# A vision tower with a top-2 mixture of experts: the low parts of a pair of tiles written in the even step instead of the odd one

**Profiler page.** How to read it: one execution, slowest core, us unless ns; L and a number is a source line. 1 busy time by engine, 2 the same in 40 slices (tenths; PEclk the granted TensorE clock), 3 DMA queues, 4 the chain that set the end, 5 groups by cost and what they waited for, 6 DMA issues and landing times.

```text
span 633.6 us, 19476 instructions
## 1 busy us (share of the span) xinstructions
PE 535.5 (85%) x7374; PEld 457.6 (72%) x7375; DVE 335.6 (53%) x784; ACT 280.1 (44%) x521; POOL 360.8 (57%) x549
## 2 busy tenths in 40 slices
PE   5799999999997999968798966205999999999992
PEld 5788887777775787757676755104888988898881
DVE  3434544676764566756555776600555445544551
ACT  0532433677786567655565632103433433333310
POOL 1833756798989226476666647870245544554454
PEclk9999999999999799998988965556999999999997
DMA  8645532857664212031421211322233332343210
GB/s 262 207 141 150 153 107 65 225 157 210 173 177 143 55 49 88 17 90 35 120 60 36 57 23 24 76 48 53 46 51 62 44 51 41 54 56 55 37 14 1
DMA packets 57554, 55.65 MB, mean 88 GB/s; under 512 B 10131, under 2 KB 50337, under 8 KB 57486
## 3 DMA queue, kind: packets, MB, share of 16 engines
q1 hardware_dynamic: 44366, 47.26, 26.2%
q0 software_dynamic: 13120, 7.42, 8.6%
HBM read 29.29 MB, written 26.75 MB: 88 GB/s over the span
## 4 chain that ended last, share of the span: by engine, by line
PE 58%; POOL 14%; ACT 10%; issue 8%; DVE 6%; DMA 3%; SPq 1%; POOLq 0%; DVEq 0%; ACTq 0%
PE psum L680 12%; PE psum L693 11%; ACT ptbuf L1109 6%; PE psum L417 5%; PE psum L452 5%; POOL slots L1311 5%; PE psum L508 4%; PE psum L498 4%; PE psum L534 3%; PE psum L544 2%; POOL xn L1242 2%; PE psum L522 2%; PE psum L666 2%; PE psum L582 1%; DMA lnq<-in_ln 1%
## 5 line engine op out<-in xcount | busy, mean ns | idle before, releaser
L1359 POOL DMA_INDIRECT out<-wq,dest x52 | 80.8, 1554 | 97.8 <-DVE wq L1018 86.0
L824 DVE TENSOR_REDUCE mx<-psum 111x12 f32<-111x1332 f32 x44 | 67.8, 1542 | 51.7 <-PE psum L498 45.8
L1311 POOL DMA_INDIRECT slots<-rows,pos_i x44 | 62.8, 1426 | 16.0 <-issue 16.0
L452 PE MATMUL psum<-xq,wq 128*128 128x222 f16 x528 | 70.4, 265 | 0.0
L1109 ACT ACTIVATE ptbuf<-psum 111x1332 f32<-111x1332 f32 x44 | 56.4, 1281 | 21.7 <-PE psum L522 21.7
L1196 ACT ACTIVATE qkbuf<-psum 128x1536 f32<-128x1536 f32 x26 | 37.7, 1451 | 63.7 <-DVE wq L1008 33.4
L680 PE MATMUL psum<-wq,w1ah 128*128 128x256 f16 x312 | 60.4, 275 | 0.2 <-issue 0.2
L417 PE MATMUL psum<-embbuf 128*111 128x192 f32 x264 | 47.7, 338 | 7.8 <-DMA embbuf<-in_x 7.8
L1189 ACT COPY wq<-psum 128x768 f16<-128x768 f16 x26 | 20.8, 799 | 74.5 <-PE psum L666 74.5
L452 PEld LDWEIGHTS psum<-xq,wq 128*128 128x128 f16 x528 | 48.9, 99 | 6.5 <-issue 3.9
L693 PE MATMUL psum<-w2h,wq 128*128 x312 | 51.2, 246 | 0.0
(11 more groups left out here) (181 smaller groups left out, 1363.3 us busy)
## 6 DMA issues: line engine op xcount, KB each, us to landing
slots<-w2l SPq DMA_DIRECT2D x16, 970.0 KB, 8.0
embbuf<-in_x SPq DMA_DIRECT2D x22, 333.0 KB, 4.3
embbuf<-in_w SPq DMA_DIRECT2D x24, 192.0 KB, 4.3
embbuf<-in_w SPq DMA_DIRECT2D x8, 576.0 KB, 5.2
embbuf<-in_w SPq DMA_DIRECT2D x8, 384.0 KB, 3.5
ptbuf<-slots SPq DMA_DIRECT2D x13, 194.0 KB, 2.4
vtbuf<-slots SPq DMA_DIRECT2D x13, 194.0 KB
rows<-in_wqkv_a SPq DMA_DIRECT2D x2, 480.0 KB
```

The lines of the kernel that those rows point to most:

```text
L452: last = nc.tensor.matmul(ps[:, n * 2 * TT:(n + 1) * 2 * TT], w, xx.rearrange("p b t -> p (b t)"), start=(i == 0), stop=(i == 4))
L824: V.tensor_reduce(slots_of_mx[:, :, 0:MT], s_ps.rearrange("p i (m t) -> p i m t", t=TT), AX, ALU.max, negate=True).then_inc(max_top, 1)
L1311: pool.indirect_dma_start(slots, bass.IndirectOffsetOnAxis(ap=pos_i[0:r, i, t:t + 1], axis=0), rows[0:r, t, :], None, bounds_check=NROWS - ...
L1359: pool.indirect_dma_start(by_token, bass.IndirectOffsetOnAxis(ap=dest[:, p, j:j + 1], axis=0), yg[:, p, j, :], None, bounds_check=last_row ...
```

**Starting point.**

| what | value |
|---|---|
| median of 3 runs | 635.19 us (634.01 to 637.08) |
| profiled execution | 635.47 us, span 633.6 us |
| mean granted TensorE clock | 0.917 |
| busy: TensorE / its weight loads | 535.5 us (85%) / 457.6 us (72%) |
| busy: GpSimd / VectorE / ScalarE | 360.8 us (57%) / 335.6 us (53%) / 280.1 us (44%) |
| chain that ended last | PE 58%, POOL 14%, ACT 10%, issue 8%, DVE 6%, DMA 3% |
| scatters of rows (L1311) | 44, 62.8 us, mean 1426 ns |

**Task.**

```python
h = tokens(x) + pos_embedding
h = h + attention1(_layernorm(h))                  # 12 heads of 16
y = _layernorm(h)                                  # what the block below works on
# the block:
y = y + _attention(_layer_norm(y, ln1_g, ln1_b), qkv_w, qkv_b, proj_w, proj_b)
xn = _layer_norm(y, ln2_g, ln2_b)
logits = xn @ gate_w
top_logits, top_idx = jax.lax.top_k(logits, 2)
gates = softmax(top_logits) at top_idx, else 0
e = gelu(einsum('td,edh->teh', xn, w1) + b1)
y = y + einsum('ted,te->td', einsum('teh,ehd->ted', e, w2) + b2, gates)
return h + y
```

**Change tried.**

`x_lo` of the pair 2u + 4, 2u + 5 is called in the even step, after `attended` and `block_in` and ahead of `row_low`, `residual`, `n_deviation` and `scatter_x`. Before, it was called in the odd step that follows, behind all of these of the even step. The number of calls, their operands and their semaphores are as before.

```diff
@@ -1318,9 +1318,6 @@
                     pool.wait_ge(tr_done, u + 2)
                     for j in range(2):
                         normalised(2 * u + 4 + j)
-                if g % 2 == 1 and u + 2 < 2 * NP:
-                    for j in range(2):
-                        x_lo(2 * u + 4 + j)
                 if g < LAST_X:
                     for j in range(2):
                         deviation(AHEAD_X + 2 * g + j)
@@ -1332,6 +1329,9 @@
                     attended(g - 1)
                 if 0 <= g - 3 < NT:
                     block_in(g - 3)
+                if g % 2 == 0 and u + 2 < 2 * NP:
+                    for j in range(2):
+                        x_lo(2 * u + 4 + j)
                 if g == O_AT:
                     pool.wait_ge(end_in, 16 * 5)
                     pool.tensor_scalar(ln2w, ln2w, XS, None, ALU.mult).then_inc(ln2_scaled, 1)
```

**Outcome.** The kernel now needs 0.9% less time.

The changed kernel takes 629.46 us (median of 20 runs, 625.07 to 635.04) and the kernel before, run beside it, 635.01 us (median of 20, 632.10 to 638.91). The ratio is 0.991, with a 95% interval from 0.9891 to 0.9929: 5.6 us faster.

What follows compares the result with a forecast made beforehand. The prediction took a loop through GpSimd, TensorE and ScalarE to bound the kernel once scatters begin. Its terms, 6.8 + 2.0 - 0.5 = 8.3 us, gave 626.9 us as likeliest, with 621.5 to 631.5 us as the range.

Steps and rivals of the forecast that it cites:

- low parts behind scatters: GpSimd from step 24 on: low parts stand behind two scatters, the first of 3.03 us, so TensorE's turns wait 4.17 us.
- No gain forecast ahead of the scatters: First-layer steps: nothing stands between old and new place of the low parts, so GpSimd's order changes only from step 24.
- TensorE's three waits for low parts: TensorE's turns in odd steps no longer wait for scatters: 4.17 + 1.40 + 1.26 = 6.8 us return.
- The second wait: TensorE idles up to 2.19 us before a transpose, for the key copy; 0.5 us gained for each of four pairs, 2 us.
- The scatters of the odd step did move up: GpSimd, odd steps: row work follows the turn, so its scatters and the next normalising move up, shortening the second wait.
- The row work pushed back: GpSimd, even steps: low parts push row work and scatters back by some 0.3 us; 0.5 us subtracted for the delay.
- The rival: Delayed row work holds up routing and, with a lower clock after it, gives all back: about 637 us; slower 0.04.

**Why the prediction was right in direction and range, and too large in size.**

The change was forecast to make the kernel faster, from 635.2 to 626.9 us; it went to 629.46 us, inside the range, with 5.6 us gained where 8.3 were forecast. That it came so near owes something to chance: the forecast left out TensorE's clock, which took part in two large terms of opposite sign, told below.

**The cause was right: low parts behind scatters.** The main cause of the 5.6 us is that GpSimd used to issue two indirect scatters of an even step (1.4 us each, the first of all 3.03 us) before it wrote the low parts for which TensorE's transposes wait at the end of the odd step. Exchanging the low parts with the two scatters alone, with the rest of GpSimd's order as before, took 626.70 and 630.14 us in two sets of 6 runs, as much as the full change. In the trace the waits of 4.17, 1.40 and 1.26 us at these transposes are gone. On what a scatter holds up, the Trainium skill, "DMA: Bandwidth & Descriptors", section "SWDGE vs HWDGE vs iDMA", says that software on GpSimd computes the descriptors of such a transfer; the trace agrees as far as it shows GpSimd busy for 1.36 to 1.46 us with each later scatter of steps 33 to 39 before its next instruction starts.

**No gain forecast ahead of the scatters: right.** From step 25 to the start of step 33 every step takes the same time in the traces of before and after, within 0.03 us, but for 0.15 us in step 29, and the first layer keeps its order. Step 24 took 8.08 us before and 6.64 us after, but 7.28 us in a second trace of the changed kernel, and 7.40 and 6.90 us with the old order in that step, so its difference is not tied to the change. (The lengths of steps here run from one step's exponentials to the next's, so the gaps at the start of TensorE's step 35 count in the length of step 34.)

**Where the gain lies: the waits were priced at their own length, with nothing for the clock, and that was the failed step.** The forecast summed TensorE's three waits for low parts, 4.17 + 1.40 + 1.26 = 6.8 us, with no term for TensorE's clock. The two later waits were worth about that at full clock: the steps that held them went from 9.05 to 7.76 us and from 8.60 to 7.43 us (the latter in the kernel with filled gaps, told below). The first wait was worth more: step 33 went from 13.59 to 7.44 us, 6.15 us, since behind the wait the kernel before ran for over 4 us at a granted clock of 0.50, that is 1.2 GHz. But the steps that follow have gaps of their own, and in a run near the median the clock falls there. In a trace of the changed kernel at 629.74 us, near the median, the clock was 0.85, 0.76, 0.76 and 0.85 in steps 34, 36, 37 and 38, and steps 33 to 39 took 67.1 us; 70.9 us before. With products that nothing reads put into those gaps (0.8 and 1.4 us in step 35, 2.2 us in step 37), the clock stayed at 1.00, the same steps took 60.3 us, and the kernel took 623.40 us. So at full clock the new order is 10.6 us shorter in these steps than the one trace of before (70.9 - 60.3), and 6.8 us of that (67.1 - 60.3) went to the lower clock; in the medians it is 6.1 us (629.5 - 623.4). The Trainium skill, "TensorE: Matmul & The Clock Gate", section "HAM oscillation — how this bites in real kernels", describes TensorE falling back to half clock in waits between bursts of matrix products, again and again; the trace agrees in kind, with 0.85 and 0.76 in these stretches, and 1.00 once the gaps are filled; the waits of the page's example are of about 3 to 5 us, while here the clock fell behind gaps of 0.8 and 1.4 us that follow each other closely.

**The first pair is not the bulk.** With only the low parts of step 32 moved, the first that stand behind scatters, the kernel gained 2.8 us, though step 33 became 6.15 us shorter: step 34 gave back 2.43 us at a clock of 0.85 for 1.00. With only those of steps 34, 36 and 38 moved, the wait of 4.16 us still there, it gained 5.2 us. By the medians the parts sum to more than the whole (8.0 against 5.6 us); the intervals do not settle that difference.

**The second wait, forecast to shrink by 0.5 us a pair: wrong.** TensorE's wait for ScalarE's copy of the keys was 2.19 us in step 37 and is 2.17 us; in step 35 it was 1.24 us and is 1.39 us, and a wait of 0.81 us for VectorE came ahead of it, so that step 34 became 0.92 us longer at full clock (9.12 to 10.04). The key copy stands behind ScalarE's casts, these behind GpSimd's normalising, and this behind the scatters of the odd step, a place in the order that the change leaves as it is: the last of them ends at 287.79 us, the copy at 290.76, TensorE starts at 290.86 us. The scatters of the odd step did move up, as forecast: the first of step 33 starts 5.68 us behind the start of the transposes both before (284.86 and 290.54 us) and after (279.00 and 284.68 us). But TensorE, which the same transposes hold up, moved up as well, so the wait between them stayed.

**The row work pushed back, forecast to cost 0.5 us: not to be seen.** It starts right behind the low parts, 0.39 us after the last of them started. The order with the row work ahead of the low parts took 626.70 us once and 630.14 us once, against 629.5 us, so no cost is shown, and one below about 2 us is not ruled out.

**The rival, that row work held up and a lower clock behind it give all back: half right.** The clock gave back 6 us, the largest term that the sum lacked, but not all. Nor is the row work seen to be its cause: with the row work ahead of the low parts step 34 took 13.09 and 12.20 us, at a clock of 0.74 and 0.86.

What stays open: what decides in which run the clock falls in these gaps. The changed kernel had 625.07 us at a mean clock of 0.927 and 632.46 us at 0.911 with the same program. How much the kernel before would gain from filled gaps was not tried, so the 10.6 us contain some of its own lower clock (0.75 in step 33, 0.85 in steps 36 and 38).

**What to carry to other kernels.**

In the program order of an engine, put the small result that another engine waits for ahead of long instructions that nobody waits for soon: here two small subtractions per tile stood behind scatters of 1.4 us. Price a wait of TensorE with the clock behind it, at the rows' own level (here 4.17 us of waiting cost 6.15 us), and ask which gaps remain once it is gone, since the lower clock can move there. A wide spread of times that follows the mean granted clock is the sign; filling the remaining gaps with idle products took the spread from 7.1 us (6 runs) to 0.9 us (5 runs) and the time down by 6.1 us.

**What the runs showed of the hardware that was not expected.**

Behind gaps of 0.8 and 1.4 us on TensorE the granted clock fell to 1.2 GHz in one execution and in another not, in the same program: step 34 took 11.53 us at a mean clock of 0.85 and 10.04 us at 1.00. With the gaps filled by products that took 0.62 and 0.95 us it was 1.00 over seven steps. The first indirect scatter of the kernel took 3.03 us, the later ones 1.35 to 1.54 us.
